# Softmax denominators from unsummed probability tiles in the first seven steps, numerators copied by ScalarE, first threshold sums earlier

**Profile.** One profiled execution on the slowest core, in us unless ns is written; L12 is line 12 of the kernel. 1 busy time (PEld: TensorE's weight loads), 2 busy tenths in 40 slices (PEclk: granted clock), 3 DMA queues, 4 the chain that ended last, 5 costly groups with the idle time before them and its releaser, 6 DMA issues.

```text
span 948.9 us, 34454 instructions; the slowest of 8 cores (943.0 to 948.9 us)
## 1 busy us (share of the span) xinstructions
PE 897.5 (95%) x13428; PEld 558.8 (59%) x13428; DVE 743.5 (78%) x1077; ACT 657.9 (69%) x777; POOL 27.4 (3%) x54
## 2 busy tenths in 40 slices
PE   2899887999899999999999999999999999999997
PEld 1447565665466666666666666666666665444443
DVE  3859889999778888877777888788777888632677
ACT  2568666887687877788888778778888875133322
POOL 0000000000000000000000000000000000100500
PEclk9999899999999999999999999999999999999999
DMA  9488795655221121111111211211101111531794
GB/s 211 149 216 264 221 295 148 224 184 183 72 58 48 46 48 47 47 37 35 48 47 36 58 47 47 47 47 46 37 25 47 47 47 47 162 128 67 198 326 165
DMA packets 30716, 100.84 MB, mean 106 GB/s; under 512 B 3680, under 2 KB 3680, under 8 KB 30304
## 3 DMA queue, kind: packets, MB, share of 16 engines
q1 hardware_dynamic: 20800, 75.56, 23.9%
q0 software_dynamic: 5152, 14.68, 7.3%
q10 hardware_dynamic: 4608, 8.39, 2.4%
HBM read 96.52 MB, written 8.39 MB: 111 GB/s over the span
## 4 chain that ended last, share of the span: by engine, by line
PE 84%; DVE 7%; issue 4%; DMA 2%; ACT 1%; DVEq 0%; SPq 0%; ACTq 0%
PE PS L375 43%; PE PS L366 15%; PE PS L506 12%; PE PS L531 11%; DVE arena L817 3%; DMA arena<-xP 2%; PE PS L551 2%; PE PS L462 1%; DVE arena L862 1%; DVE arena L757 1%; ACT arena L684 1%; PE PS L424 1%; DVE arena L769 0%; DVE arena L788 0%; PE PS L453 0%
## 5 line engine op out<-in xcount | busy, mean ns | idle before, releaser
L375 PE MATMUL PS<-arena 64*64 64x512 bf16 x8128 | 691.4, 379 | 10.2 <-DVE arena L788 2.8
L684 ACT ACTIVATE arena<-PS 128x1024 bf16<-128x1024 f32 x512 | 512.9, 1023 | 107.4 <-PE PS L506 102.5
L375 PEld LDWEIGHTS PS<-arena 64*64 64x64 bf16 x8128 | 403.5, 107 | 143.8 <-issue 21.7
L531 PE MATMUL PS<-arena 64*64 64x512 bf16 x2048 | 316.5, 379 | 12.7 <-DVE arena L844 9.5
L506 PE MATMUL PS<-arena 64*64 64x512 bf16 x2048 | 303.7, 378 | 0.2
L862 DVE TENSOR_TENSOR arena<-arena 128x1024 bf16<-128x1024 bf16 x256 | 174.6, 683 | 24.7 <-ACT arena L684 24.7
L531 PEld LDWEIGHTS PS<-arena 64*64 64x64 bf16 x2048 | 125.2, 107 | 54.1 <-issue 25.3
L506 PEld LDWEIGHTS PS<-arena 64*64 64x64 bf16 x2048 | 120.5, 106 | 53.3 <-issue 28.7
L366 PE MATMUL PS<-arena 128*128 128x512 bf16 x656 | 147.8, 379 | 0.0
L366 PEld LDWEIGHTS PS<-arena 128*128 128x128 bf16 x656 | 64.0, 98 | 77.7 <-issue 0.8
L869 DVE TENSOR_TENSOR arena<-arena 128x1024 bf16<-128x1024 bf16 x128 | 88.6, 692 | 13.4
(11 more groups left out here) (49 smaller groups left out, 375.6 us busy)
## 6 DMA issues: line engine op xcount, KB each, us to landing
arena<-w1b SPq DMA_DIRECT2D x16, 1024.0 KB, 6.5
arena<-w2b SPq DMA_DIRECT2D x16, 1024.0 KB, 5.6
arena<-w1b SPq DMA_DIRECT2D x32, 512.0 KB, 4.1
arena<-w2b SPq DMA_DIRECT2D x32, 512.0 KB, 3.3
arena<-xP SPq DMA_DIRECT2D x16, 512.0 KB, 4.4
arena<-xT POOLq DMA_DIRECT2D x32, 256.0 KB, 10.1
outT<-arena ACTq DMA_DIRECT2D x32, 256.0 KB, 4.2
arena<-wvb POOLq DMA_DIRECT2D x2, 1024.0 KB, 14.4
```

The lines of the kernel that those rows point to most:

```text
L375: mm = e.matmul(bank(BANK[u])[64 * m:64 * m + 64, :], stationary[c][rows, 64 * m:64 * m + 64], moving[c][rows, :], start=(r == 0 and c == ...
L531: mm = e.matmul(bank(4)[64 * hh:64 * hh + 64, :], vt[rows, col:col + 64], pt[g % PR][rows, 1024 * k + 512 * hh:1024 * k + 512 * hh + 512], ...
L684: e.activation(out=pt[g % PR].rearrange("p (k h c) -> p k h c", k=2, h=2)[:, :, r, :], in_=PS[:, 1024 * r:1024 * r + 1024].rearrange("p (k ...
```

**Timings so far.**

- time, median of 3 runs: 951.98 us (951.96 to 967.76)
- the profiled execution's own time: 950.57 us
- its span, slowest core: 948.9 us (cores 943.0 to 948.9)
- granted clock, cores: 0.991 to 0.995
- TensorE busy: 897.5 us, 95%
- VectorE busy: 743.5 us, 78%
- ScalarE busy: 657.9 us, 69%
- HBM read, written: 96.52 MB, 8.39 MB

**Reference program.**

```python
def _quantize(W):                                   # one threshold for a whole matrix
    gamma = jnp.mean(jnp.abs(W))
    return jnp.clip(jnp.round(W / (gamma + EPS)), -1.0, 1.0)

xn = _layernorm(x)
q, k, v = (xn @ Wq.T), (xn @ Wk.T), (xn @ Wv.T)     # 16 heads of 64
attn = jnp.einsum('bqhd,bkhd->bhqk', q, k) * scale * pmask
attn = softmax(attn)                                # exp, and a sum over the keys
s = jnp.einsum('bhqk,bkhd->bqhd', attn, v)
h = relu(xn @ quantize(W1).T + b1)
g = silu(h @ quantize(W2).T + b2)
out = x + s * g
```

**Patch.**

- The copy of the numerators out of PSUM bank 4 (one 128x512 copy a step) moves from VectorE to ScalarE, between the two exponentials of the group after the step's last one.
- Of the 64 absolute sums of 128x1024 the first six are done at the end of x's phase, and their three transfers of 1 MB are issued among the last tiles of x. The other 26 for W1 are spread over groups 0 to 18, those for W2 start at group 20 rather than 21.
- For steps 0 to 6 (`NS1 = 7`) no pair or four sums are formed. Each of the eight `tile_sum` results stays in its own buffer (buffers that the feed-forward network or x's phase use at other times), and the denominator is a ring unit of eight slots that sends all eight through the matrix of ones, into a bank of the ring: 32 matmuls of 64x64x512 rather than 8. Steps 7 to 31 keep the sums and `den`.

```diff
+NS1 = 7
+def den_unit_at(g):
+    return g // 8 - 1 if g % 8 == 2 and 0 < g // 8 <= NS1 else None
 def den_at(g):
-    return g // 8 - 1 if g >= 10 and g % 8 == 2 else None
+    return g // 8 - 1 if g % 8 == 2 and g // 8 > NS1 else None
+SUMS = [[("h", i) for i in range(8)],
+        [("h", i) for i in range(8, 16)],
...
+        [("wv", 3), ("aq", 0), ("aq", 1), ("h", 14), ("h", 15), ("wv", 0), ("wv", 1), ("wv", 2)]]
+    if den_unit_at(_g) is not None:
+        RING.append(("D", den_unit_at(_g)))
...
-GAM_AT = {}
+GAM_AT = {-1: list(range(2 * GR))}
+for _i in range(2 * NGAM - 2 * GR):
+    GAM_AT.setdefault((3 * _i) // 4, []).append(2 * GR + _i)
 for _i in range(2 * NGAM):
-    GAM_AT.setdefault((5 * _i) // 8, []).append(_i)
-for _i in range(2 * NGAM):
-    _g = 21 + (9 * _i) // 8
+    _g = 20 + (9 * _i) // 8
     GAM_AT.setdefault(_g + (_g % 8 == 0), []).append(2 * NGAM + _i)
...
+            if tc >= KC - 2 * GR and tc % 2 == 0:        # SyncE, in the loop over x's tiles
+                for_threshold((tc - KC) // 2 + GR)
...
+        def den_half(r, u):
+            rows = slice(64 * r, 64 * r + 64)
+            for j in range(8):
+                for hh in range(2):
+                    mm = e.matmul(bank(BANK[u])[64 * hh:64 * hh + 64, :], ones[rows, :],
+                                  home[SUMS[u[1]][j]][rows, 512 * hh:512 * hh + 512],
+                                  start=(r == 0 and j == 0), stop=(r == 1 and j == 7), tile_position=(64 * r, 64 * hh))
+                if j == 7:
+                    mm.then_inc(p_u if r == 1 else p_hu, 1)
+                yield j == 7
...
+            if den_unit_at(w) is not None:               # TensorE, upper rows of group w
+                yield from unit_half(0, ("D", den_unit_at(w)))
             if w < NGR and SLOT[w] is not None:
                 yield from unit_half(0, SLOT[w])
...
+        def numerators(itp):                             # ScalarE
+            e.wait_ge(p_pv, (itp + 1) * KC)
+            if itp >= 2:
+                e.wait_ge(v_s, itp - 1)
+            e.activation(out=un[itp % 2][:], in_=bank(4), func=AF.Copy).then_inc(a_n, 1)
...
         for g in range(NGR + 2):
+            if g >= 1 and den_unit_at(g - 1) is not None:
+                ln_den(den_unit_at(g - 1))
             if g >= 2 and SLOT[g - 2] in ON_ACT:
                 out_of_psum(SLOT[g - 2])
             if g < NGR:
                 exps(0, g)
-                if den_at(g) is not None:
-                    ln_den(den_at(g))
+            if g >= 9 and g % 8 == 1:
+                numerators(g // 8 - 1)
+            if den_at(g) is not None:
+                ln_den(den_at(g))
+            if g < NGR:
                 exps(1, g)
...
+        for i in GAM_AT[-1]:                             # VectorE, after the loop over x's tiles
+            absolute_sum(i)
         out_of_psum(("K", 0, TS - 1))
         for g in range(NGR + 2):
...
-            if g >= 5 and g % 4 == 1:
+            if g > 8 * NS1 + 4 and g % 4 == 1:
                 four_sum(g // 4 - 1)
-            if g >= 9 and g % 8 == 1:
-                numerators(g // 8 - 1)
             if g >= 13 and g % 8 == 5:
                 attended(g // 8 - 1)
             if 1 <= g <= NGR:
                 tile_sum(g - 1)
-            if 2 <= g <= NGR and g % 2 == 0:
+            if 8 * NS1 < g <= NGR and g % 2 == 0:
                 two_sum(g // 2 - 1)
```

More of the change, by code:

```diff
@@ L65, in build_slots, with step_before @@
     return slot, fs
+NS1 = 7
+def den_unit_at(g):
+    return g // 8 - 1 if g % 8 == 2 and 0 < g // 8 <= NS1 else None
 def den_at(g):
-    return g // 8 - 1 if g >= 10 and g % 8 == 2 else None
+    return g // 8 - 1 if g % 8 == 2 and g // 8 > NS1 else None
+SUMS = [[("h", i) for i in range(8)],
+        [("h", i) for i in range(8, 16)],
+        [("h", i) for i in range(2, 8)] + [("aq", 0), ("aq", 1)],
+        [("h", i) for i in range(8, 16)],
+        [("wv", i) for i in range(4)] + [("aq", 0), ("aq", 1), ("aq", 2), ("odd", 0)],
+        [("h", i) for i in range(12, 16)] + [("even", 0), ("wv", 0), ("wv", 1), ("wv", 2)],
+        [("wv", 3), ("aq", 0), ("aq", 1), ("h", 14), ("h", 15), ("wv", 0), ("wv", 1), ("wv", 2)]]
+def step_before(home, step):
+    return max((i for i in range(min(step, NS1)) if home in SUMS[i]), default=None)
 SLOT, TAIL = build_slots()
@@ L108 @@
 for _u in UNITS:
-    _n[_u in ON_ACT] += 1
-    EV_AT[_u] = _n[_u in ON_ACT]
-GAM_AT = {}
+    if _u[0] != "D":
+        _n[_u in ON_ACT] += 1
+        EV_AT[_u] = _n[_u in ON_ACT]
+GAM_AT = {-1: list(range(2 * GR))}
+for _i in range(2 * NGAM - 2 * GR):
+    GAM_AT.setdefault((3 * _i) // 4, []).append(2 * GR + _i)
 for _i in range(2 * NGAM):
-    GAM_AT.setdefault((5 * _i) // 8, []).append(_i)
-for _i in range(2 * NGAM):
-    _g = 21 + (9 * _i) // 8
+    _g = 20 + (9 * _i) // 8
     GAM_AT.setdefault(_g + (_g % 8 == 0), []).append(2 * NGAM + _i)
@@ L143, in block_after @@
     return None
-STAGE = []
+STAGE = [("gam", i // 2) for i in GAM_AT[-1] if i % 2 == 0]
 for _g in range(NGR + 2):
@@ L203, in build_nc @@
     odd, even = at(o, 1024, BF16), at(o + 2048, 1024, BF16)
+    home = {("aq", i): aq[i] for i in range(AR)}
+    home.update({("odd", 0): odd, ("even", 0): even})
     o += 4096
@@ L228, in build_nc @@
     wv = [at(o_h + 20480, DC * 512, BF16), at(o_y + 8192 * GR, DC * 512, BF16)]
+    home.update({("h", i): at(o_h + 2048 * i, 1024, BF16) for i in range(16)})
+    home.update({("wv", i): at(o_y + 8192 * GR + 2048 * i, 1024, BF16) for i in range(4)})
     xs = [at(o_h + 4096 * i, 1024, F32) for i in range(XR)]
@@ L291, in build_nc @@
     a_sg, a_lnv, a_rs, a_xn, a_v = sem("a_sg"), sem("a_lnv"), sem("a_rs"), sem("a_xn"), sem("a_v")
-    a_exp, a_ln, a_rc, a_u = sem("a_exp"), sem("a_ln"), sem("a_rc"), sem("a_u")
+    a_exp, a_n, a_ln, a_rc, a_u = sem("a_exp"), sem("a_n"), sem("a_ln"), sem("a_rc"), sem("a_u")
     v_c, v_sg, v_st, v_mv, v_xh = sem("v_c"), sem("v_sg"), sem("v_st"), sem("v_mv"), sem("v_xh")
-    v_u, v_n, v_s, v_t = sem("v_u"), sem("v_n"), sem("v_s"), sem("v_t")
+    v_u, v_s, v_t = sem("v_u"), sem("v_s"), sem("v_t")
     v_f, v_q = sem("v_f"), sem("v_q")
@@ L310, in sync_program, with for_threshold @@
     def sync_program(e):
+        def for_threshold(i):
+            src = (w1d if i < NGAM else w2d)[256 * (i % NGAM):256 * (i % NGAM + 1), :]
+            if i >= GR:
+                e.wait_ge(v_gam, 2 * (i - GR + 1))
+            e.dma_start(out=gam[i % GR][:], in_=src.rearrange("(b p) n -> p b n", p=128)
+                        ).then_inc(d_gam[i % GR], 16)
         for tc in range(KC):
@@ L320, in sync_program @@
                 e.dma_start(out=b2r[:], in_=b2d[:]).then_inc(d_b2, 16)
+            if tc >= KC - 2 * GR and tc % 2 == 0:
+                for_threshold((tc - KC) // 2 + GR)
         for kind, i in STAGE:
             if kind == "gam":
-                src = (w1d if i < NGAM else w2d)[256 * (i % NGAM):256 * (i % NGAM + 1), :]
                 if i >= GR:
-                    e.wait_ge(v_gam, 2 * (i - GR + 1))
-                e.dma_start(out=gam[i % GR][:], in_=src.rearrange("(b p) n -> p b n", p=128)
-                            ).then_inc(d_gam[i % GR], 16)
+                    for_threshold(i)
             else:
@@ L382, in wait_for_bank @@
         def wait_for_bank(u):
-            if u in PREV:
+            if u in PREV and PREV[u][0] == "D":
+                e.wait_ge(a_ln, PREV[u][1] + 1)
+            elif u in PREV:
                 wait_out_of_psum(e, [PREV[u]])
@@ L395, in wait_for_operands @@
                     e.wait_ge(d_wv[1], 16)
+            elif u[0] == "D":
+                e.wait_ge(v_t, 8 * u[1] + 8)
             else:
@@ L436, in unit_half @@
                                       [wv[1][:, c * 512:(c + 1) * 512] for c in range(8)])
+            elif u[0] == "D":
+                yield from den_half(r, u)
             else:
@@ L518, in pv @@
                 if j == 0 and itp >= 1:
-                    e.wait_ge(v_n, itp)
+                    e.wait_ge(a_n, itp)
                 if g == HP // 2 * TS * 8:
@@ L545, in den @@
                 e.wait_ge(a_exp, 2 * g)
-                e.wait_ge(v_q, 2 * itp + 2)
+                e.wait_ge(v_q, 2 * (itp - NS1) + 2)
             else:
-                e.wait_ge(p_hd, itp + 1)
+                e.wait_ge(p_hd, itp - NS1 + 1)
             for k in range(2):
@@ L561, in last_den @@
             if k == 0:
-                e.wait_ge(v_n, NITP)
-                e.wait_ge(v_q, n + 2)
+                e.wait_ge(a_n, NITP)
+                e.wait_ge(v_q, n - 2 * NS1 + 2)
             for q in range(4):
@@ L686, in exps @@
                          scale=0.125, bias=-4.0).then_inc(a_exp, 1)
-        def ln_den(itp):
-            e.wait_ge(p_d, itp + 1)
-            e.activation(out=lnd[:], in_=bank(4 if itp == NITP - 1 else 2), func=AF.Ln).then_inc(a_ln, 1)
+        def numerators(itp):
[3 more added lines that the diff above has]
```

(41 more changed lines are left out.)

**Effect.** The kernel now needs 3.0% more time.

The changed kernel takes 979.99 us (median of four executions, 978.52 to 981.82) where the kernel before takes 951.97 us: a ratio of 1.0297 with a 95% interval of 1.0256 to 1.0338. It is 28.0 us slower. In each of its four executions some cores, two to six of the eight and always in neighbouring pairs, had a mean granted clock near 0.96; in the profiled one they were cores 2 to 7.

A forecast was written before the change was run, and what follows sets the result against it. It took VectorE, 90 to 91% busy, to hold TensorE back from 70 to 260 us. About 60 + 109 = 169 us for 190 gains 21, with 1 lost to x's tiles: 931 us predicted, range 922 to 945.

The forecast's parts named there:

- a gain of 21 us: Attention steps with threshold sums, 70 to 260 us: about 60 + 109 = 169 us for 190, 21 us gained.
- 1 us for x's tiles: End of x's phase: x's tiles share the transfers with the early threshold transfers, 1 us lost.
- VectorE at 81%, less than the 87% at which TensorE runs full later: Attention steps, 70 to 260 us: VectorE's load beside TensorE's floor of 162 us, which won't quite be reached.
- relieved as forecast: VectorE in the attention steps with threshold sums: of 172.8 us of work about 132 are left.
- A 91% busy engine: VectorE, 90 to 91% busy in order from 70 to 260 us, delays evictions and numerators; TensorE loses some 37 us.
- The copies on ScalarE in the later steps: 25 later steps: 0.6 us each on ScalarE, counted as nothing since it also waits for denominators before its logarithms.
- The forecast's own way to end slower: Copy delays second exponential and TensorE: 25 x 0.6 = 15 us, matmuls 9.3, gain only 5; 971 us, chance 0.03.
- the six early sums themselves run beside TensorE's last projections: End of x's phase: six absolute sums at 1211 ns (7.3 us), moved there from the attention steps, run beside TensorE's projections.

**Why the prediction was wrong.**

The forecast was 931 us, from a gain of 21 us in the attention steps with the threshold sums, less 1 us for x's tiles. (Its own terms add up to 932.) Measured were 980 us. Two steps failed: the 21 us did not come, and the early threshold part, counted at 1 us, cost 27.4.

**The main cause is the three early threshold transfers.** They were counted at 1 us, "x's tiles sharing the transfers". With those transfers alone put back behind x's last tile, the kernel took 959.7 instead of 980.0 us; with the early sums put back as well, 952.6 us, the time of before. So the transfers make 20.3 and the whole early part 27.4 of the 28.0 us. It acts in two ways.

- *x's last tiles come late.* The three transfers of 1 MB stand between the last tiles in SyncE's queue. VectorE waited 7.3 us for the last tile on core 0, TensorE's projections behind it ran at a granted clock of 0.50 for 6.8 us, and the first scores moved from 69.5 to 81.0 us. The forecast looked at the transfers that leave the attention steps and not at what they push back: each is as long as two tiles of x, and every tile is needed at once. The Trainium skill, "DMA: Bandwidth & Descriptors", section "Queues, rings and completion order", says that each DMA engine takes the descriptors of one ring in order; the trace agrees, with a median time to landing for x's tiles of 6.7 us after and 4.4 before.
- *Part of the cores lose clock.* From the start of the attention steps at 80 us to about 240 us the granted clock is 0.81, in the profiled execution on six cores; on the slowest this cost 16.7 us against a core of the same execution at full clock. Mean clocks near 0.96 came on two to six cores in all four executions of the change, and in seven of nine with the early part alone, against two of the 45 executions of the kernel before that ran beside the experiments. With the transfers put back it came in none of six. It isn't the pause: eight extra reductions that delay the start by about as much cost 9.1 us against the kernel before beside it, and no clock (961.4 us, five executions). It isn't the denser denominators or the copies: those without the early part took 952.6 us at 0.996 or more. Added to that pause, transfers at a share of 0.94 to 1.00 while TensorE resumes brought it in four of four executions (967.1 us); the changed kernel with the transfer at that moment held back showed it in none of four. So a pause and traffic together, while TensorE takes up its work, made the low clock common here, and neither the pause without traffic nor the kernel before, which has the traffic (a share of 1.00 from 68 to 72 us) and no pause, did. What more is needed stays open: in the same executions other cores resumed beside the same traffic without it; with the transfers put back, or the fourth held, TensorE also paused and resumed beside transfers some microseconds later, and it did not come; and the two executions of the kernel before show that it can come without the added pause.

**The gain of 21 us was not there even without the early part.** The step that failed is "VectorE at 81%, less than the 87% at which TensorE runs full later", that is, that a relieved VectorE lets TensorE come close to its pace. VectorE was relieved as forecast. But with the denominators as ring units alone the kernel took 952.7 us. From 70 to 276 us VectorE was 27 us less busy (mean of the cores), and yet TensorE ran only 164 matmuls more, as many as the units add, and stood idle for 19.8 us instead of 21.8. On core 0, which gained most, the 17.4 us of idle time that are left have nine ends, of which none is above 4 us: the numerators' copy 3.9, evictions of V units on ScalarE 3.7, of K blocks 2.3, of a feed-forward unit 1.5, two that the profile doesn't explain with 3.4 together, and smaller ones. Of the 9.5 us that the context matmuls had waited there for the copy, 3.9 stayed. A 91% busy engine was taken for the only one that held TensorE, and what its relief gave just paid for the units. Which of the small waits would have to go for more is open. ScalarE's new wait for the unit's last matmuls looked like the place where the gain went, 15.3 us in seven steps; with the logarithm moved behind the exponentials the wait vanished and the time stayed (953.3 us).

**The copies on ScalarE in the later steps** were counted as nothing, since ScalarE waits before its logarithms anyway. They cost 5.3 us in 24 steps: 530.5 us with them and 525.3 with the copies back on VectorE. The forecast's own way to end slower had this cost at 15 us and the units' matmuls at 9.3, and from them 971 us; its sign was right and its size three times too high, and it wasn't what made the kernel slower. In the first steps the copies gave 5 us (step 7's logarithm at 275.8 instead of 280.9 us, mean of the cores), which is all that came of the 21, so that they come out even.

**What was right:** that the six early sums themselves run beside TensorE's last projections (6.84 us in one piece from 71.2 us, while VectorE would have waited), and that fewer sums in the attention steps are worth their time in the kernel before: with the early part alone a start that was 11.3 us late had shrunk to 4.4 us by step 7 (means of the cores), while after a pause without fewer sums 8.5 of 9.4 us were left. With units and copies this repayment is missing: the cores at full clock need 210 and 212 us for that stretch, against 207 without the early part. The low clock also costs more with them, 14 to 19 us against 10 to 13 (mean of the cores with it against those without, in the same execution). These two are what the runs show of why the early part costs 12.8 us on the kernel before and 27.4 us beside units and copies; no run parts them.

**What to carry to other kernels.**

Before a transfer is moved earlier, read what stands behind it in the same queue: three transfers of 1 MB among tiles that were just in time cost 11 us of start, and all that was saved by them was 7.3 us on an engine that the rest of the change had relieved anyway. Before an engine at 91% is relieved, list the other waits of TensorE: here VectorE lost 27 us of work, and TensorE's idle time only 2 of 21.8 us, since it had nine small ends, none above 3.9 us on the core shown. And when a change moves transfers, compare the granted clock core by core around the place where TensorE resumes, before the difference is looked for in the schedule.

**What the runs showed of the hardware that was not expected.**

- A granted clock of 0.81 that holds for 160 us, from about 80 to 240 us, on neighbouring pairs of cores, in one execution on cores 2 to 7, in others on one or two pairs. It is neither 1.2 GHz (0.50) nor 2.4 GHz (1.00), and it ends while TensorE has as much to do as before: from about 241 us on core 5 is back at 1.00. It lasted the same 161.2 us on all six cores of one execution, which ran 2148 to 2249 matmuls from 80 to 240 us, and 160.4 and 160.5 us on the pair of another kernel (the one before with a pause and transfers at its end). The Trainium skill, "TensorE: Matmul & The Clock Gate", Part 1, tells of a peak-current limiter that takes a whole die to 13/16 of the clock, beside the two levels; 13/16 is 0.81, and the rows agree with that.
- After a pause in which TensorE was busy for 0.36 of 4 us, the clock stood at 0.50 for the next 4 us of full work and was back near 1.00 after that (0.94, 1.00); this costs a few microseconds only.
- Such stretches at 0.50 also stand in the attention steps of the kernel before, two to four on each core. On core 0 the context matmuls waited 3.0 us for the numerators' copy, until 99.6 us, and the clock was 0.50 from 98.4 to 105.2 us. With units and copies and without the early part, six of the eight cores had none in their attention steps (core 0: a mean of 1.00 from 80 to 240 us, against 0.97 before), and yet the kernel took the same time.
